# A gated cross-attention block with eight experts: per-head sums turned by transposes, expert tiles written out, norm and routing steps at other places

## The chip, the cores and the metric

The kernel runs on one core of a Trainium2 chip. The metric is the device time of one execution in microseconds (us); lower is better. The engines are named as the profile names them: PE (matrix multiply; PEld is its weight load), DVE (vector), ACT (scalar), POOL (general purpose), SP (the queue that issues most transfers). A lower granted clock of PE shows in the column PEclk as a share of full speed.

## What is computed

32 sequences of 100 tokens with 128 channels attend to 1444 context tokens of 64 channels, in 16 heads of 8 channels. The result is added to the tokens through a gate, normed, and every token goes to the best two of eight experts. The norm, gelu and sigmoid helpers are left out here.

```python
def reference(x, ctx_512, g_xattn, g_ffn, Wq, Wkv, Wo, wqkv, w1, w2):
    # cross-attention, 16 heads of 8 channels
    Q = (layernorm(x) @ Wq.T).reshape(B, 100, 16, 8)
    K, V = split((ctx_512 @ Wkv.T).reshape(B, 1444, 2, 16, 8))
    attn = softmax(einsum('bqhd,bkhd->bhqk', Q, K) * 8 ** -0.5)
    O = einsum('bhqk,bkhd->bqhd', attn, V).reshape(B, 100, 128)
    x = x + tanh(g_xattn) * (O @ Wo.T)
    # experts: the gate is a small attention over q, k, v of the 8 experts
    h = layernorm(x)
    q, k, v = split(h @ wqkv.T, 3)
    logits = einsum('bsej,bsj->bse', softmax(q[..., :, None] * k[..., None, :]), v)
    top, idx = top_k(logits, 2); scores = softmax(top)
    out = sum over the two chosen e of scores * ((silu(h @ w1a[e].T) * (h @ w1g[e].T)) @ w2[e].T)
    return x + tanh(g_ffn) * out
```

## The kernel before, in words

There is no scheduler: each engine's program is written out by Python loops, and semaphores tie them together. After an opening stage (first norm, Q, the first keys) a loop over the 32 sequences, here called items (`for i in range(B)`), runs twelve macro steps m = 0 to 11 each. A macro step of PE has two score units `scores(i, u)` (u = 2m and 2m+1, four bf16 matmuls each), two product units `product(i, u)` of the step before (probabilities times values, four f32 matmuls on four column groups), and at the places "a", "b" and "c" between them the uses that the table `PLAN` puts there. A use is a piece of work for one of three PSUM banks that are handed out in turn (`lay_out`, banks 4 to 6): `s` (39 per item, a rough score matmul whose row maximum DVE takes, for items ahead), `k` and `v` (keys and values of later items, two banks each), `m` (the maxima turned), `o` and `y` (output of the item before), and per group of four items `n` (the normed rows turned), `r` (their gate logits) and `c` (a count of tokens per expert ahead of each token). `BEFORE` holds, for each use, the use whose bank it takes over, and `freed` names the semaphore that PE waits for until that one is drained. So a bank that is drained late holds up the third use after it, and all that PE has behind that.

ACT does the exponentials (`exps(i, u)`, 800 columns each, into a ring of four), and within a macro step, in this order: `exps(i, 2m)`, the high part of a key piece made in the step before (`high_k`), `exps(i, 2m+1)`, at m = 0 the copy of the item's product sums (`copy_o`), and last the drains of the step's uses in the order a, b, c (`take_k`, `take_v`, `take_turned`, `take_mixed`, `take_spots`). DVE takes the maxima (`take_max`, L926), the output's division and sum (`divide`, `add_y`), and behind each macro step the small steps that `STEPS` lists: l1 to l11 of the second norm (`second_norm`; l11 writes the normed rows, `choice`, L1019 and L1022) and r1 to r30 of the routing (`routing`). POOL splits keys into bf16 parts (`part_k`, twelve pieces of some 0.9 us), spreads Q over heads (`block_q`), takes the norm's root between l6 and l7 (`root`), and issues the scatters of rows to HBM.

The output of an item: PSUM bank 7 holds, per pair of heads, sums and denominators in four blocks of 32 partitions. `copy_o` brings them to SBUF (`o_sum`), `gather` (L1293 to L1301) multiplies them by eight constant 0/1 matrices so that numerators and denominators of all heads stand on 128 partitions, `divide` divides 128x100 by 128x100, and `make_y` multiplies by Wo.

After the loop the tail finishes the last items and the routing, and then 57 expert tiles of 128 rows run: PE turns the rows (`turn_x`), multiplies by w1 of the tile's expert (L1448), by w2 (L1457, two tiles later) and turns the hidden rows (L1466); ACT does silu and copies, DVE the product and the gate, POOL the scatter. The expert's number comes from a table in SBUF into a register (`expert`, L1424), and addresses in the weights are computed from it. `tiles` (L433) writes out the first four tiles, then runs a hardware loop of thirteen rounds of four tiles, in which places in the table and semaphore targets come from registers, then the last tile.

## Time and profile before

| | us |
|---|---|
| median of 3 runs (lowest, highest) | 1462.69 (1460.97, 1465.61) |
| profiled execution, own time | 1461.5 |
| its span | 1459.0 |
| busy PE, DVE, ACT, POOL | 1299.4, 1028.3, 855.8, 573.7 |

The span is what the trace covers; 2.5 us of the execution's own time lie around it. Busy PE says how long some matmul was under way, also one that is waited for, so it is no measure of how much of the array is used.

### The profile page before, as it was taken

The numbers are of one execution on the slowest core, as the hardware profiler recorded it, in microseconds if no ns is written. First come the engines' busy times: TensorE is split into PE (matmuls) and PEld (weight loads), VectorE is DVE, ScalarE is ACT, GpSimd is POOL, SyncE is SP. The second block draws the span as 40 slices with busy tenths as digits, with TensorE's granted clock in tenths as the row PEclk, the third lists the DMA queues.
The fourth block names the chain that finished last, engine by engine and source line by source line (L and its number), as shares of the span: only waits on it lengthen the run. The fifth ranks groups of instructions, "written<-read, shape, count | busy, mean of one in ns | idle before, by whom it ended". The sixth has DMA issues, their size and how long they took to land.

```text
span 1459.0 us, 34795 instructions
## 1 busy us (share of the span) xinstructions
PE 1299.4 (89%) x13120; PEld 792.2 (54%) x13121; DVE 1028.3 (70%) x2250; ACT 855.8 (59%) x1421; POOL 573.7 (39%) x576
## 2 busy tenths in 40 slices
PE   2789999999999999999999999999999997099991
PEld 1235656555655565556556555655566565067771
DVE  6967777787778787877787878777877764333333
ACT  2246667566767675667666666665767565044440
POOL 6044443333544254335343543254326303523331
PEclk9769999999999999999999999999999999599996
DMA  5446665656666666665666666666666554111115
GB/s 118 49 63 86 81 77 77 77 77 77 88 77 77 77 89 77 77 77 89 77 77 77 89 77 77 77 88 77 77 77 89 76 67 148 45 46 49 51 47 144
DMA packets 94802, 114.63 MB, mean 79 GB/s; under 512 B 38420, under 2 KB 63636, under 8 KB 94530
## 3 DMA queue, kind: packets, MB, share of 16 engines
q1 hardware_dynamic: 89250, 104.49, 51.4%
q0 software_dynamic: 5408, 8.15, 2.4%
q8 instruction: 99, 1.62, 0.6%
q14 instruction: 45, 0.37, 0.1%
HBM read 26.09 MB, written 10.30 MB: 25 GB/s over the span
## 4 chain that ended last, share of the span: by engine, by line
PE 74%; DVE 14%; issue 5%; DMA 2%; POOL 2%; ACT 2%; SPq 1%; DVEq 0%; ACTq 0%; POOLq 0%
PE ps L1397 18%; PE ps L1286 17%; PE ps L1383 17%; DVE maxes L926 6%; PE ps L1448 5%; PE ps L1275 4%; PE ps L1299 4%; PE ps L1264 4%; DVE choice L1019 2%; POOL sorted_rows L581 2%; PE ps L1457 1%; DVE v_ones L1220 1%; DVE xn L893 1%; SPq L545 1%; ACT v_ones L846 1%
## 5 line engine op out<-in xcount | busy, mean ns | idle before, releaser
L926 DVE TENSOR_REDUCE maxes<-ps 128x1 f32<-128x482 f32 (+3 forms) x1248 | 748.7, 648 | 170.6 <-PE ps L1286 166.3
L779 ACT ACTIVATE probs<-ps 128x800 f32<-128x800 f32 (+1 forms) x768 | 613.9, 839 | 261.2 <-PE ps L1383 255.8
L1286 PE MATMUL ps<-k_hi,q_block 128*128 128x482 bf16 (+3 forms) x1248 | 412.2, 384 | 28.3 <-DVE maxes L926 25.8
L1383 PE MATMUL ps<-q_stack,k_stack 98*128 98x200 bf16 (+1 forms) x3072 | 363.3, 252 | 1.7 <-ACT probs L779 1.5
L1397 PE MATMUL ps<-probs,v_ones 128*32 128x200 f32 x6144 | 348.1, 343 | 4.5 <-issue 4.5
L1383 PEld LDWEIGHTS ps<-q_stack,k_stack 98*128 98x128 bf16 (+1 forms) x3072 | 271.7, 102 | 97.3 <-issue 44.2
L605 POOL TENSOR_TENSOR k_mid<-k_full,k_hi 128x361 bf16<-128x361 f32 x128 | 113.1, 883 | 509.6 <-ACT k_hi L705 498.3
L1397 PEld LDWEIGHTS ps<-probs,v_ones 128*32 128x32 f32 x6144 | 161.7, 109 | 160.1 <-issue 73.2
L1286 PEld LDWEIGHTS ps<-k_hi,q_block 128*128 128x128 bf16 (+1 forms) x1248 | 111.0, 100 | 178.3 <-DVE maxes L926 102.0
L610 POOL TENSOR_TENSOR k_lo<-k_rest,k_mid 128x361 bf16<-128x361 f32 x128 | 112.5, 879 | 10.1
L607 POOL TENSOR_TENSOR k_rest<-k_full,k_hi 128x361 f32<-128x361 f32 x128 | 112.2, 876 | 0.0
L594 POOL TENSOR_TENSOR q_block<-q_part,hmask 128x1600 bf16<-128x1600 bf16 x32 | 92.0, 2875 | 37.9 <-PE ps L1286 37.8
L696 ACT ACTIVATE k_full<-ps 128x722 f32<-128x722 f32 (+1 forms) x84 | 50.7, 628 | 79.5 <-PE ps L1264 55.3
L581 POOL DMA_INDIRECT expert_out<-v_ones,t_dest x57 | 55.2, 968 | 106.1 <-DVE v_ones L1225 102.5
L581 POOL DMA_INDIRECT sorted_rows<-choice,place x64 | 64.0, 1000 | 75.0 <-DVE place L1130 48.5
L718 ACT ACTIVATE v_ones<-ps 128x256 f32<-128x256 f32 (+1 forms) x128 | 50.0, 434 | 71.7 <-PE ps L1275 71.7
L1448 PE MATMUL ps<-k_stack,v_ones 128*128 x228 | 83.3, 489 | 7.8 <-DVE v_ones L1220 5.1
L1220 DVE TENSOR_TENSOR v_ones<-v_ones,ps 128x352 f32<-128x352 f32 x57 | 29.7, 521 | 62.8 <-ACT v_ones L846 62.8
L1264 PE MATMUL ps<-ctx,wk 64*128 64x361 f32 x256 | 58.9, 531 | 16.2 <-DMA ctx<-in_ctx_t 7.5
L1275 PE MATMUL ps<-wv,ctx 64*128 64x128 f32 (+1 forms) x768 | 61.7, 293 | 3.5 <-DVE maxes L926 1.8
L1275 PEld LDWEIGHTS ps<-wv,ctx 64*128 64x128 f32 (+1 forms) x768 | 48.1, 184 | 24.5 <-DVE maxes L926 18.8
L846 ACT ACTIVATE v_ones<-ps 128x352 f32<-128x352 f32 x57 | 26.4, 463 | 53.4 <-PE ps L1448 53.4
(143 smaller groups left out, 966.6 us busy)
## 6 DMA issues: line engine op xcount, KB each, us to landing
k_stack<-k_hi SPq DMA_DIRECT2D x96, 361.0 KB, 8.7
k_stack<-k_mid SPq DMA_DIRECT2D x64, 361.0 KB, 14.9
ctx<-in_ctx_t SPq DMA_DIRECT2D x64, 180.5 KB, 3.3
k_stack<-k_lo SPq DMA_DIRECT2D x32, 361.0 KB, 17.2
q_stack<-q_part SPq DMA_DIRECT2D x384, 12.5 KB
v_ones<-sorted_rows SPq DMA_DIRECT2D x57, 65.0 KB, 1.8
k_stack<-expert_out SPq DMA_DIRECT2D x16, 200.0 KB
k_stack<-in_w_t SPq DMA_DIRECT2D x1, 2816.0 KB, 9.5
```

The source lines that it names most:

```text
L581: pool.indirect_dma_start(dst, bass.IndirectOffsetOnAxis(ap=where, axis=0), src, None) \
L605: pool.tensor_tensor(k_mid[:, par, of], k_full[:, of], k_hi[:, par, of], ALU.subtract) \
L607: pool.tensor_tensor(k_rest[:, of], k_full[:, of], k_hi[:, par, of], ALU.subtract) \
L610: pool.tensor_tensor(k_lo[:, par, of], k_rest[:, of], k_mid[:, par, of], ALU.subtract) \
L779: act.activation(probs[0:r, u % 4, :].rearrange("p (a n) -> p a n", a=2), ps[0:r, 2 * (u % 2):2 * (u % 2) + 2, 0:CT], ACT.Exp).then_inc(ex ...
L926: dve.tensor_reduce(maxes[0:r, b % 2, t, c:c + 1], ps[0:r, BANKS["s", b, n][0], 0:CH[c]], AX.X, ALU.max).then_inc(sm_taken, 1)
L1264: mm = pe.matmul(ps[:, banks[h], 0:QUARTER], wk[half, :], ctx[half, b % 2, c * QUARTER:(c + 1) * QUARTER], start=True, stop=True)
L1275: mm = pe.matmul(ps[0:r, banks[h], at_:at_ + D], ctx[rows, b % 2, t * 128:t * 128 + r], wv[rows, :], start=True, stop=True)
L1286: pe.matmul(ps[0:r, BANKS["s", b, n][0], 0:CH[c]], rows, k_hi[:, b % 2, CO[c]:CO[c] + CH[c]], start=True, stop=True).then_inc(sm_made, 1)
L1383: mm = pe.matmul(ps[0:r, 2 * (u % 2) + n // 2, (n % 2) * PW:(n % 2 + 1) * PW], k_stack[0:KROWS, i % 2, hp, at_:at_ + r], q_stack[0:KROWS, ...
L1397: mm = pe.matmul(ps[32 * n:32 * n + 32, OB, half * PW:(half + 1) * PW], v_ones[:, i % 2, t, 4 * half + n, :], probs[:, u % 4, n * PW:(n + ...
L1448: mm = pe.matmul(ps[:, 2 * par + n, 0:F], t_x[:, par, :], w1[:, bass.ds(e * (2 * F) + n * F, F)], start=True, stop=True)
```

## The change

The output's `gather` goes. `turn_sums` turns the four 100-column blocks of `o_sum` by four transposes instead, so that queries stand on partitions; the division there is a reciprocal of 100x16 and two products of 100x64 (`o_head`). A new use `z` at (m = 2, "a") turns `o_head` back by one transpose (`turn_heads`), ACT copies it to `o_norm` (`take_heads`) in the drains of macro step 2, and `y` goes on as before. The `o` bank is free when DVE has read it, the `z` bank when ACT has copied it. Two constants of 256 KB each, `pnum` and `pden`, are not loaded any more. In the tables: l1 to l6 stand at m = 7 to 9 in twos (before: m = 4 to 9), l7 to l11 at m = 0, 0, 1, 1, 2 of the next item (before: m = 11 and 0 to 3), `n` at m = 4 and `r` at m = 6 (before 5 and 7), and `c` at (m = 0, "b") of the following item (before: m = 11, "a"). The last two groups' own steps keep their places. The expert stage is written out tile by tile with constant places and targets, and the register with a tile's expert is loaded once, right behind the w1 matmuls of the tile before it.

```diff
+            put(i, 2, "a", ("z", i - 1, 0))
...
-            for m, names in enumerate((["l1"], ["l2"], ["l3"], ["l4"], ["l5"], ["l6"]), 4):
+            for m, names in ((7, ["l1", "l2"]), (8, ["l3", "l4"]), (9, ["l5", "l6"])):
...
-            put(at + 1, 5, "a", ("n", g, 0))
+            put(at + 1, 4, "a", ("n", g, 0))
...
-            put(at + 2, 11, "a", ("c", g, 0))
+            put(last, 0, "b", ("c", g, 0))
...
             elif kind == "o":
+                eng.wait_ge(oh_ready, b + 1)
+            elif kind == "z":
                 eng.wait_ge(on_ready, b + 1)
...
-        def tiles(eng, body, lag=0):
-            values = {}
-            for s in range(PEEL):
-                body(s, s // SLOTS, s % SLOTS, s, values)
-            with eng.Fori(0, (TILES - 1 - PEEL) // SLOTS) as it:
...
+        def tiles(body, lag=0):
+            for s in range(TILES + lag):
+                body(s, s // SLOTS, s % SLOTS)
...
+            def take_heads(b):
+                act.wait_ge(oh_turned, b + 1)
+                if b >= 1:
+                    act.wait_ge(y_made, b)
+                act.activation(o_norm[:], ps[:, BANKS["z", b, 0][0], 0:NQ], ACT.Copy).then_inc(on_ready, 1)
...
             def divide(b):
-                dve.reciprocal(den_inv[:], ps[:, bank, 0:NQ]).then_inc(inv_ready, 1)
+                dve.reciprocal(inv, bank[:, :, :, :, 2 * HD]).then_inc(inv_ready, 1)
                 dve.wait_ge(inv_ready, b + 1)
...
-                dve.tensor_tensor(o_norm[:], ps[:, bank, 128:128 + NQ], den_inv[:], ALU.mult).then_inc(on_ready, 1)
+                for u in (0, 1):
+                    last = dve.tensor_tensor(to[:, :, u], bank[:, :, u, :, u * HD:(u + 1) * HD],
+                                             inv[:, :, u].unsqueeze(3).to_broadcast([NQ, 2, 4, HD]), ALU.mult)
+                last.then_inc(oh_ready, 1)
...
-            def gather(b):
-                for pick_, at_ in ((pden, 0), (pnum, 128)):
-                    for n in range(4):
-                        mm = pe.matmul(ps[:, bank, at_:at_ + NQ], pick_[:, n, :], o_sum[:, n * NQ:(n + 1) * NQ],
+            def turn_sums(b):
+                for n in range(4):
+                    mm = pe.transpose(ps[0:NQ, BANKS["o", b, 0][0], n * 128:(n + 1) * 128],
+                                      o_sum[:, n * NQ:(n + 1) * NQ], idn[:])
                 mm.then_inc(nd_made, 1)
+            def turn_heads(b):
+                pe.wait_ge(oh_ready, b + 1)
+                pe.transpose(ps[:, BANKS["z", b, 0][0], 0:NQ], o_head[:], idn[0:NQ, 0:NQ]).then_inc(oh_turned, 1)
...
-                    e = expert(values, s, step)
+                    e = experts[s]
                     pe.wait_ge(t_x_ready, s + 1)
...
                     mm.then_inc(t_h_made, 1)
+                    if s + 1 < TILES:
+                        load_expert(s + 1)
```

First place: PE in macro steps 1 and 2 of an item, from the output's sums to the third `s` of step 2, with the semaphores that are waited for. 128x200 from `q_stack` is a score unit, 32x200 a product unit, 128x482 and 128x480 are `s`. Before:

```order
L1299 MATMUL ps<-o_sum,pden 128x100 [waits o_copied,sm_taken]
L1299 MATMUL ps<-o_sum,pden 128x100 x3
L1299 MATMUL ps<-o_sum,pnum 128x100 x4
...
L1286 MATMUL ps<-k_hi,q_block 128x482 [waits sm_taken]
L1383 MATMUL ps<-q_stack,k_stack 128x200 [waits exp_done]
L1383 MATMUL ps<-q_stack,k_stack 128x200 x3
L1286 MATMUL ps<-k_hi,q_block 128x480 [waits on_ready]
L1383 MATMUL ps<-q_stack,k_stack 128x200 [waits exp_done]
L1383 MATMUL ps<-q_stack,k_stack 128x200 x3
L1286 MATMUL ps<-k_hi,q_block 128x482 [waits sm_taken] x2
```

And with the change:

```order
L1287 MATMUL ps<-idn,o_sum 100x128 [waits o_copied,sm_taken]
L1287 MATMUL ps<-idn,o_sum 100x128 x3
...
L1377 MATMUL ps<-q_stack,k_stack 128x200 [waits exp_done]
L1377 MATMUL ps<-q_stack,k_stack 128x200 x3
L1293 MATMUL ps<-idn,o_head 128x100 [waits oh_ready]
L1276 MATMUL ps<-k_hi,q_block 128x480 [waits sm_taken]
L1377 MATMUL ps<-q_stack,k_stack 128x200 [waits exp_done]
L1377 MATMUL ps<-q_stack,k_stack 128x200 x3
L1276 MATMUL ps<-k_hi,q_block 128x482 [waits sm_taken]
L1276 MATMUL ps<-k_hi,q_block 128x482 [waits on_ready]
```

Eight matmuls became four transposes, one transpose came in ahead of the first `s` of step 2, and it is now the third `s` there that waits for `on_ready`, which ACT signals and no longer DVE.

Second place: DVE around l11 in the item behind a group. `maxes` are the row maxima, `xs` the output's sum, `stats` its statistics, `choice` is l11. Before:

```order
L951 RECIPROCAL den_inv<-ps 128x100
L955 TENSOR_TENSOR o_norm<-ps,den_inv 128x100
L926 TENSOR_REDUCE maxes<-ps 128x1 x2
L1009 TENSOR_SCALAR ln<-ln 100x4
L926 TENSOR_REDUCE maxes<-ps 128x1 x3
L1012 TENSOR_TENSOR ln<-ln 100x4
L961 SCALAR_TENSOR_TENSOR xs<-ps,g_tanh,xs 100x128
L906 BN_STATS stats<-xs 100x6
L926 TENSOR_REDUCE maxes<-ps 128x1 x3
L1019 TENSOR_SCALAR choice<-xs,ln 100x2x128 x4
L1022 COPY choice<-packed 100x8
```

And with the change:

```order
L938 RECIPROCAL den_inv<-ps 100x16
L943 TENSOR_TENSOR o_head<-ps,den_inv 100x8x8 x2
L910 TENSOR_REDUCE maxes<-ps 128x1 x2
L999 TENSOR_SCALAR ln<-ln 100x4
L1002 TENSOR_TENSOR ln<-ln 100x4
L910 TENSOR_REDUCE maxes<-ps 128x1 x3
L1009 TENSOR_SCALAR choice<-xs,ln 100x2x128 x4
L1012 COPY choice<-packed 100x8
L951 SCALAR_TENSOR_TENSOR xs<-ps,g_tanh,xs 100x128
L890 BN_STATS stats<-xs 100x6
L910 TENSOR_REDUCE maxes<-ps 128x1 x13
```

l11 moved ahead of the output's sum and of three maxima, from the end of step 3 to the end of step 2.

Third place: PE in macro step 4 of the same item, where `n` (from `choice`) stands now. Before, `n` stood a step later, and the three `s` of step 4 waited for keys and maxima alone:

```order
L1383 MATMUL ps<-q_stack,k_stack 128x200 [waits exp_done]
L1383 MATMUL ps<-q_stack,k_stack 128x200 x3
L1286 MATMUL ps<-k_hi,q_block 128x480 [waits k_taken]
L1286 MATMUL ps<-k_hi,q_block 128x482 [waits k_taken]
L1286 MATMUL ps<-k_hi,q_block 128x482 [waits sm_taken]
```

And with the change:

```order
L1303 MATMUL ps<-idn,choice 128x100 [waits norm_ready,k_taken]
L1303 MATMUL ps<-idn,choice 128x100 x3
L1377 MATMUL ps<-q_stack,k_stack 128x200 [waits exp_done]
L1377 MATMUL ps<-q_stack,k_stack 128x200 x3
L1276 MATMUL ps<-k_hi,q_block 128x480 [waits k_taken]
L1276 MATMUL ps<-k_hi,q_block 128x482 [waits sm_taken]
L1276 MATMUL ps<-k_hi,q_block 128x482 [waits x2_ready]
```

`n` came in between the two score units, and the third `s` of the step now waits until ACT has copied `n` out.

## Rows read from the trace of the kernel before

**Rows 1.** The page's part 4: shares of the span by engine on the last-ending chain.

```profile
PE 74%; DVE 14%; issue 5%; DMA 2%; POOL 2%; ACT 2%; SPq 1%; DVEq 0%; ACTq 0%; POOLq 0%
```

**Rows 2.** Busy time by stretch, the item loop: us, PE, PEld, DVE, ACT, POOL, PEclk, DMA, GB/s.

```profile
237.00:1190.00 953.00, 918.12 (x10107) 552.79 (x10105) 752.19 (x1526) 634.23 (x953) 393.32 (x392) 0.98 0.62 80
```

**Rows 3.** The same view, sum over ten items that hold no l11, `r` or `c`.

```profile
sum 337.46, PE 335.22 PEld 202.78 DVE 265.81 ACT 237.36 POOL 175.10; mean PE 33.52 PEld 20.28 DVE 26.58 ACT 23.74 POOL 17.51
```

**Rows 4.** The same view, sum over the seven items that hold l11, `n` and `r`.

```profile
sum 285.13, PE 260.64 PEld 154.50 DVE 216.84 ACT 173.33 POOL 89.44; mean PE 37.23 PEld 22.07 DVE 30.98 ACT 24.76 POOL 12.78
```

**Rows 5.** Timeline of a plain item, steps 1 and 2: start, us, engine, line, what [idle before].

```profile
522.30 1.06 PE L1299 MATMUL ps<-o_sum,pden 128*128 128x100 f32 x8
...
524.08 0.37 PE L1286 MATMUL ps<-k_hi,q_block 128*128 128x482 bf16 x1
...
525.41 0.51 PE L1383 MATMUL ps<-q_stack,k_stack 98*128 98x200 bf16 x4
...
525.96 1.56 ACT L779 ACTIVATE probs<-ps 128x800 f32<-128x800 f32 x2 [2.62 <-PE ps L1383]
...
526.55 0.10 PEld L1286 LDWEIGHTS ps<-k_hi,q_block 128*128 128x128 bf16 x1 [0.23 <-DVE maxes L926]
...
527.70 0.33 PEld L1264 LDWEIGHTS ps<-ctx,wk 64*128 64x128 f32 x4 [0.34 <-DVE maxes L926]
```

**Rows 6.** Groups by line, expert stage: ACT's copy of 128 columns; count | busy us, mean ns.

```profile
L830 ACT ACTIVATE v_ones<-ps 128x128 f32<-128x128 f32 x46 | 12.6, 274 | 0.0
```

**Rows 7.** Timeline of an item that holds l11, steps 3 to 7.

```profile
563.35 0.35 DVE L961 SCALAR_TENSOR_TENSOR xs<-ps,g_tanh,xs 100x128 f32<-100x128 f32 x1 [1.40 <-PE ps L1305]
...
564.61 0.87 POOL L605 TENSOR_TENSOR k_mid<-k_full,k_hi 128x361 bf16<-128x361 f32 x1 [12.11 <-ACT k_hi L705]
...
565.65 0.77 ACT L696 ACTIVATE k_full<-ps 128x722 f32<-128x722 f32 x1 [0.39 <-PE ps L1264]
...
566.53 3.59 DVE L1019 TENSOR_SCALAR choice<-xs,ln 100x256 f32<-100x256 f32 x4
...
567.04 0.81 ACT L705 ACTIVATE k_hi<-k_full 128x722 bf16<-128x722 f32 x1
...
571.49 1.15 PE L1286 MATMUL ps<-k_hi,q_block 128*128 128x480 bf16 x2 [2.94 <-DVE maxes L926]
...
574.99 0.49 ACT L747 ACTIVATE x_turned<-ps 128x400 f32<-128x400 f32 x1
...
580.24 0.81 PE L1318 MATMUL ps<-wr,x_turned 128*100 128x24 f32 x8
```

**Rows 8.** Busy time by stretch: behind the hole of that item, and around another hole.

```profile
572.00:576.00 4.00, 4.00 (x27) 2.07 (x26) 2.36 (x5) 1.22 (x2) 3.17 (x4) 0.50 0.40 42
610.00:620.00 10.00, 8.11 (x92) 4.57 (x90) 7.72 (x18) 4.94 (x7) 8.07 (x9) 1.00 0.48 52
```

**Rows 9.** Timeline, l11 of the eighth group (three items), where POOL runs no `part_k`.

```profile
1216.66 1.18 DVE L1019 TENSOR_SCALAR choice<-xs,ln 100x256 f32<-100x256 f32 x3
```

**Rows 10.** Timeline of PE, the count `c` of one group (its second part).

```profile
1061.35 1.04 PE L1330 MATMUL ps<-count,packed 100*128 100x32 f32 x8
```

**Rows 11.** Busy time by stretch: first looped tile's w1 matmuls to the last tile's.

```profile
1286.51:1423.04 136.53, 129.22 (x728) 97.21 (x728) 52.12 (x209) 60.93 (x208) 50.32 (x52) 1.00 0.17 49
```

**Rows 12.** Timeline of PE, one tile of the written-out four at the stage's start.

```profile
1281.71 1.35 PE L1448 MATMUL ps<-k_stack,v_ones 128*128 x4
...
1283.57 0.49 PE L1466 MATMUL ps<-idn,v_ones 128*128 128x128 f32 x3
1283.89 0.27 PE L1434 MATMUL ps<-idn,v_ones 128*128 128x128 f32 x1
1284.01 1.35 PE L1448 MATMUL ps<-k_stack,v_ones 128*128 x4
```

**Rows 13.** Groups by line, the stretch of rows 11: w1's weight loads and their idle time.

```profile
L1448 PEld LDWEIGHTS ps<-k_stack,v_ones 128*128 128x128 f32 x209 | 35.5, 189 | 27.6 <-issue 16.6
```

**Rows 14.** Timeline of POOL: its first key split, behind the constants.

```profile
20.67 0.86 POOL L605 TENSOR_TENSOR k_mid<-k_full,k_hi 128x361 bf16<-128x361 f32 x1 [11.36 <-DMA g_in<-in_g_f]
```

More of the change, by code:

```diff
@@ L130, in schedule @@
         if g < A_LAST:
[L131 removed]
+            for m, names in ((7, ["l1", "l2"]), (8, ["l3", "l4"]), (9, ["l5", "l6"])):
                 then(at, m, g, *names)
[L133 to L134 removed]
+            for m, names in enumerate((["l7", "l8"], ["l9", "l10"], ["l11"])):
                 then(at + 1, m, g, *names)
[L136 to L137 removed]
+            put(at + 1, 4, "a", ("n", g, 0))
+            put(at + 1, 6, "a", ("r", g, 0))
             for m, name in ((8, "r1"), (9, "r2"), (10, "r3"), (11, "r4")):
@@ L798, in _ @@
                                 take_v(b, n)
+                            elif kind == "z":
+                                take_heads(b)
                             elif kind == "n":
@@ L814, in _ @@
             for kind, b, n in TAIL:
-                if kind == "n":
+                if kind == "z":
+                    take_heads(b)
+                elif kind == "n":
                     take_turned(b)
@@ L854, in act_tile @@
                         .then_inc(t_turn_ready, 1)
-            tiles(act, act_tile, lag=1)
+            tiles(act_tile, lag=1)
         @block.vector
@@ L1211, in take_dest, with dve_tile @@
                 dve.tensor_copy(t_dest[:, slot:slot + 1], t_row[:, slot, D + 1:D + 2]).then_inc(t_dest_ready, 1)
-            def dve_tile(s, turn, slot, step, values):
+            def dve_tile(s, turn, slot):
                 par = slot % 2
-                if not isinstance(s, int) or s < TILES:
+                if s < TILES:
                     take_dest(s, turn, slot)
                     dve.wait_ge(t_silu_done, s + 1)
-                    if not isinstance(s, int) or s >= 2:
+                    if s >= 2:
                         dve.wait_ge(t_turned, s - 1)
@@ L1346, in make @@
                 elif kind == "o":
-                    gather(b)
+                    turn_sums(b)
+                elif kind == "z":
+                    turn_heads(b)
                 elif kind == "y":
@@ L1450, in pe_tile @@
                     mm.then_inc(t_h_made, 1)
-                if not isinstance(s, int) or s >= 2:
-                    e = expert(values, s - 2, step - 2)
+                    if s + 1 < TILES:
+                        load_expert(s + 1)
+                if s >= 2:
+                    e = experts.pop(s - 2)
                     pe.wait_ge(t_turn_ready, s - 1)
-                    if not isinstance(s, int) or s >= 3:
+                    if s >= 3:
                         pe.wait_ge(t_y_ready, s - 2)
@@ L1468, in pe_tile @@
                     mm.then_inc(t_turned, 1)
-            tiles(pe, pe_tile, lag=2)
+            tiles(pe_tile, lag=2)
 _OUT = (B, NQ, D)
```

117 lines of the change are left out of this document (46 added, 71 removed).

## The prediction

> **What bounds the kernel now.** First read the chain of waits [rows 1]: PE carries 74% of it, DVE 14%. A share over stages with different limits decides nothing, so next come stretches. In the item loop PE is busy 918 of 953 us [rows 2]. Items without l11, `r` or `c` take 337.46 us for ten, 33.75 each, with PE busy 33.52 of them [rows 3]: there the time is PE's, and only less PE work or fewer holes can shorten it. The seven items with l11, `n` and `r` take 285.13 us, 40.73 each, with PE busy 37.23 [rows 4]: 3.5 us idle per item, and busy time that is too long for the work. The timelines [rows 5, 7] say where. In the expert stage 52 tiles take 136.53 us, 2.626 each [rows 11]. So three places count: the output's turn in 30 items, l11 in seven, the period of 52 tiles. Measured beside no change, some 0.3% (4.4 us) can be told apart. The sum is made on the profiled execution, 1461.5 us, which lies 1.2 below the median of the runs, 1462.69.
>
> **(a) The gather, 30 items in the loop.** Eight matmuls start at 522.30 and the next `s` at 524.08 [rows 5]: 1.78 us. Four transposes take their place. In the expert stage three begin at 1283.57, a fourth at 1283.89, and the next work at 1284.01 [rows 12]: 0.32 + 0.12 = 0.44. That frees 1.34; `z` takes 0.12 back. But the drain goes from DVE to ACT. The third `s` of step 2 will wait until ACT has copied `o_norm`, and ACT has both exponentials of the step ahead of that copy. Before, the first score unit starts at 525.41, the exponentials at 525.96 (0.55 later, idle 2.62 us for PE's scores) and take 1.56 [rows 5]. Now the unit starts 1.34 earlier, at 524.07; the exponentials run from 524.62 to 526.18; the copy (0.27 for 128 columns, [rows 6]) ends at 526.45, and PE goes on at some 526.50. Before, that same `s` began at 526.55 [rows 5]. So the freed time turns into a hole of about 1.4 us in front of it, and 0.05 is left. Behind it, the keys' weight load had waited 0.34 us for DVE's maxima [rows 5], which will be done earlier; I take 0.10 of it. Together −0.15 per item, −4.5 us. Bounds: if maxima that are late now come in time at both places, −0.4 (0.23 covered twice by the hole, and 0.34); if ACT is late by one more copy, +0.3. That is −12 to +9. The division is shorter on DVE, which is not waited for here: nothing.
>
> **(b) Item 31 and the tail.** There no `s` stands behind `z`, so the shorter turn counts: −1.3, and I take −1.5 with the lighter division; 0 to −3.
>
> **(c) l11, seven items.** Before, l11 runs at 566.53 for 3.59 us [rows 7], while POOL splits keys from 564.61 on; the same operation takes 1.18 us for three items without such a split beside it [rows 9], 0.39 each. PE waits 2.94 us for maxima that stand behind l11 [rows 7], and right behind that hole the granted clock is 0.50 [rows 8], the lower of its two levels. Now l11 stands at the end of step 2, where POOL idles (12.11 us up to 564.61, [rows 7]). There it costs 4 x 0.39 = 1.6 and a small copy (0.35 at most, as `add_y`'s): 1.6 to 1.95 us. DVE had 1.40 us idle ahead of `add_y` there [rows 7], and its division got shorter, so `add_y` moves little, and the hole and the slow clock go. What comes new: `n` at step 4 waits for `take_k`, which ends at 565.65 + 0.77 = 566.42 [rows 7], some 0.35 later than PE comes there; `n` itself is 0.44 as the transposes above. Its copy is queued behind exponentials: ACT's `high_k` ends at 567.04 + 0.81 = 567.85, one exponential of 0.78 follows (half of [rows 5]), then the copy of 0.49 [rows 7], to 569.12. PE gets to the `s` that waits for it at 566.42 + 0.44, a score unit of 0.51, and two `s` of 0.2 to 0.37 each: 567.8 to 568.1. So a new hole of 1.0 to 1.4; I take 1.4. `r` is 0.81 [rows 7] and runs where it also ran. An item: 33.75 + 0.35 + 0.44 + 1.4 + 0.81 = 36.75 against 40.73. That is −4.0 each, **−28 us**. Bounds: if l11 only comes off the 2.94 hole and 1 us is given back, −2 each (−14); with neither new hole nor wait, −5.5 (−38).
>
> **(d) The count `c`** is the same 1.04 us [rows 10], at another place; its bank holds up the last `s` of step 0 by one copy behind an exponential, 0.2 us in seven places: +1.4, 0 to +3. The moved l1 to l10 go to DVE's idle time (26.58 busy of 33.75, [rows 3]); in twos they delay a maximum by one small step: nothing, up to +2.
>
> **(e) The expert stage.** In the loop the weight loads of w1 are idle 27.6 us, 16.6 of it "issue" [rows 13], which no wait explains: 0.32 per tile. In the four tiles that are written out already, one's w1 matmuls start at 1281.71, the next at 1284.01 [rows 12]: 2.30. So 52 x (2.626 − 2.30) = **−17 us**, and the two views agree. Bounds −13 (0.25 per tile) to −19 (all of the PE stretch that is idle and half of that overlap). A much longer program must be fetched. The unrolled item loop shows a stretch where PE is busy 8.11 of 10 us without a lower clock [rows 8]: a hole of 1.9. A few hundred instructions more could bring one or two such, +2 to +4, inside the bounds. [...]
>
> **(f) The start.** 512 KB less are loaded; at the 80 GB/s of the loop [rows 2] that is at most 6.5 us of transfer. POOL's first split waits 11.36 us for a constant [rows 14]. But earlier splits only run beside other DVE work, as l11 shows what that costs. I take 0, with −6.5 and +2.5 as ends.
>
> **Sum:** −4.5 − 1.5 − 28 + 1.4 − 17 = −49.6; 1461.5 − 49.6 = 1411.9, and on the median's scale **1413 us**.
>
> **Rivals.** *A, the gather's saving is real:* ACT's copy is not what ends last, because PE reaches that `s` later than I work out. Then 1.34 − 0.12 per item is kept, 1.07 more than my 0.15: 30 x 1.07 = 32 less, 1381 us. For it: PE is busy 33.52 of 33.75, so saved PE work should count. Against: the order puts the copy behind both exponentials. Chance 0.12. *B, tiles bound elsewhere:* PE is busy 129.22 of the 136.53 us [rows 11]; if only those 7.3 us of idleness can go, since the rest is waited for at the scatter or the weights, the stage gives −7 and the time is 1423. Against: [rows 12]. Chance 0.12. *C, l11 gives half:* `add_y` behind it comes late and `y`'s bank with it, −2 each: 14 more, 1427. Chance 0.10. *D, slower:* the new hole of 1.4 us in front of the third `s` of step 2 lowers the clock, as the 2.94 us hole did: 4 us at 0.50 [rows 8] hold back 2.0 us of work. In 30 items and behind the seven holes at step 4, 37 x 2.0 = 74 us: 1413 + 74 = 1487, slower than before by 24. It decides somewhere between a hole of 1.9 us, behind which the clock stayed at 1.00 [rows 8], and 2.94; 1.4 lies below both. [...] Chance 0.03. *E:* the parts undo each other, within 0.3%: 0.02.
>
> **How the numbers follow.** The forecast has 0.61. The likeliest case's own range, with the bounds of (a), (c) and (e) taken as independent (some 10, 12 and 4), is 1397 to 1430. B and C lie in it; both together, or C with the bad end of (a), reach 1437. Down, half of A's extra saving gives 1397, and three quarters 1389. So 1388 to 1437; A in full, D and E stay out. Faster by over 0.3% is all but D and E: 0.95; same 0.02; slower 0.03.
>
> **What would show it.** (a): a hole of some 1.4 us ahead of the third `s` of step 2, released by ACT's `take_heads`, plain items at 33.6; A would show 32.5. (c): l11 in some 1.6 us, items of 36 to 37 us, clock 1.00, a hole at step 4 behind `take_turned`. (e): a period of 2.30 without "issue" ahead of w1; B shows waits in its place. D shows a lower clock in plain items. Plain items over 34 us or tiles over 2.5 make the prediction wrong.

## The result and the profile after

The change takes 1420.99 us in the median of four runs (1419.63 to 1424.66), beside 1464.15 us for the kernel before on the same chip: a ratio of 0.971 with a 95% interval of 0.968 to 0.974, a gain of 43 us. The forecast was 1413 us and a gain of 50. In a later set the same kernel took 1420.21 us (five runs, 1414.20 to 1425.36; ratio 0.9701, 0.9677 to 0.9725). The profiled execution is the longest of the first four: own time 1424.66 us against 1461.5 before, so the two traces differ by 37 us. Its span and the chain of waits, from the page:

```profile
span 1422.8 us, 33598 instructions
...
PE 74%; DVE 10%; issue 6%; ACT 4%; DMA 2%; POOL 2%; SPq 1%; ACTq 0%; POOLq 0%; DVEq 0%
```

Beside [rows 1], DVE lost 4 points of the chain and ACT won 2. Where, the busy time by stretch tells. The first line below is the sum over the ten items that answer to [rows 3], the second over the seven with l11 [rows 4], the third the stretch of the 52 tiles [rows 11].

```profile
sum 338.48, PE 324.51 PEld 190.55 DVE 259.04 ACT 238.82 POOL 175.74; mean PE 32.45 PEld 19.06 DVE 25.90 ACT 23.88 POOL 17.57
...
sum 258.93, PE 239.97 PEld 139.45 DVE 197.60 ACT 173.66 POOL 88.56; mean PE 34.28 PEld 19.92 DVE 28.23 ACT 24.81 POOL 12.65
...
1266.11:1387.45 121.34, 120.41 (x730) 96.60 (x729) 55.68 (x209) 61.04 (x208) 50.34 (x52) 1.00 0.20 57
```

Ten plain items hold 10.7 us less PE work and yet take 1.0 us longer (two of them are 1.4 and 1.6 us longer than their like, with holes of 1.29 and 1.25 us of a kind that is told below; the others take 33.40 to 33.67 us). The l11 items give 26.2 us, the tiles 15.2: those two are the gain. The whole difference of the two traces, from the start of one stretch to that of the next, is 36.2 us:

| stretch | before | after | difference |
|---|---|---|---|
| start to the first turn of `o_sum` | 131.1 | 133.6 | +2.5 |
| seven items with l11 | 285.1 | 258.9 | −26.2 |
| six items behind those | 214.3 | 221.4 | +7.1 |
| sixteen other items | 544.6 | 543.5 | −1.1 |
| the last two of the loop | 55.0 | 52.7 | −2.2 |
| last turn to the first tile | 45.9 | 45.6 | −0.3 |
| first to last tile's w1 matmuls | 147.0 | 131.7 | −15.3 |
| the end | 36.0 | 35.4 | −0.6 |

The timeline of the item that answers to [rows 5] shows what became of the shorter turn:

```profile
522.09 0.60 PE L1287 MATMUL ps<-idn,o_sum 128*100 128x128 f32 x4
522.53 0.37 PE L1276 MATMUL ps<-k_hi,q_block 128*128 128x482 bf16 x1
...
524.20 0.25 PE L1293 MATMUL ps<-idn,o_head 100*128 100x100 f32 x1
524.29 0.37 PE L1276 MATMUL ps<-k_hi,q_block 128*128 128x480 bf16 x1
524.40 1.56 ACT L762 ACTIVATE probs<-ps 128x800 f32<-128x800 f32 x2 [1.27 <-PE ps L1377]
...
525.85 0.26 ACT L723 ACTIVATE o_norm<-ps 128x100 f32<-128x100 f32 x1
526.17 0.38 PE L1276 MATMUL ps<-k_hi,q_block 128*128 128x482 bf16 x1 [0.96 <-ACT o_norm L723]
```

The turn takes 0.44 us (522.09 to 522.53) in place of 1.78. Then the third `s` of step 2 stands still for 0.96 us, until ACT's copy, which begins only when both exponentials are through. From the sums to that `s` it is 4.08 us, 4.25 before. Over the loop this one wait, the view of the line says, comes to 28.8 us in 30 items.

The item of l11, as in [rows 7]:

```profile
560.96 1.38 DVE L1009 TENSOR_SCALAR choice<-xs,ln 100x256 f32<-100x256 f32 x4
...
562.25 0.17 DVE L1012 COPY choice<-packed 100x8 f32<-100x8 f32 x1
...
563.02 0.35 DVE L951 SCALAR_TENSOR_TENSOR xs<-ps,g_tanh,xs 100x128 f32<-100x128 f32 x1 [0.61 <-PE ps L1297]
...
564.35 0.87 POOL L589 TENSOR_TENSOR k_mid<-k_full,k_hi 128x361 bf16<-128x361 f32 x1 [11.88 <-ACT k_hi L682]
...
566.15 0.56 PE L1303 MATMUL ps<-idn,choice 100*128 100x100 f32 x4 [0.21 <-ACT k_full L673]
...
568.12 0.51 ACT L730 ACTIVATE x_turned<-ps 128x400 f32<-128x400 f32 x1
568.69 0.38 PE L1276 MATMUL ps<-k_hi,q_block 128*128 128x482 bf16 x1 [1.23 <-ACT x_turned L730]
```

l11 and its copy now take 1.46 us (560.96 to 562.42) where they had 3.59 and a copy, because they end 1.9 us before POOL's first split. The 2.94 us hole is gone and with it the lower clock: 1.00 in all seven items. In its place stand 0.21 us ahead of `n` and 1.23 us ahead of the `s` whose bank `n` had.

The expert tiles run as the four that were written out before [rows 12], 2.29 us from w1 to w1:

```profile
1284.24 0.49 PE L1463 MATMUL ps<-idn,v_ones 128*128 128x128 f32 x3
1284.57 0.27 PE L1429 MATMUL ps<-idn,v_ones 128*128 128x128 f32 x1
1284.68 1.35 PE L1443 MATMUL ps<-k_stack,v_ones 128*128 x4
...
1286.97 0.46 PE L1443 MATMUL ps<-k_stack,v_ones 128*128 x1
```

Two things went the other way. In the items behind l11 (36.02 us where undisturbed, 35.37 before), DVE's routing steps meet a PE that is early: the reduction `route` delays the maxima, and an `s` waits for them right behind the turn.

```profile
592.63 0.60 PE L1287 MATMUL ps<-idn,o_sum 128*100 128x128 f32 x4
592.82 0.42 DVE L1063 TENSOR_REDUCE route<-outer 100x32 f32<-100x256 f32 x1
593.15 1.22 DVE L910 TENSOR_REDUCE maxes<-ps 128x1 f32<-128x482 f32 x2
593.86 0.38 PE L1276 MATMUL ps<-k_hi,q_block 128*128 128x482 bf16 x1 [0.63 <-DVE maxes L910]
```

And at the start POOL's key splits begin at 19.62 us instead of 20.67 [rows 14], in the middle of the first norm on DVE. Its small steps, 0.2 us each without a split beside them, take up to 0.8, and the first normed rows begin at 24.21 us, where before they began at 20.67 (1.1 us of that is x, whose last statistics also begin later, at 18.3 us instead of 17.2):

```profile
19.51 0.21 DVE L861 SCALAR_TENSOR_TENSOR tmp<-tmp,stats 100x32 f32<-100x32 f32 x1
19.62 0.86 POOL L589 TENSOR_TENSOR k_mid<-k_full,k_hi 128x361 bf16<-128x361 f32 x1 [10.30 <-DMA g_in<-in_g_f]
19.75 0.80 DVE L862 TENSOR_TENSOR tmp<-tmp,stats 100x32 f32<-100x32 f32 x1
...
24.21 7.28 DVE L877 TENSOR_SCALAR xn<-xs,mean,rstd 100x128 f32<-100x128 f32 x12
```

### The profile page after: what moved, and what is told of

It is laid out like the page before. It is cut to its first block, busy times and chain, and to the rows that moved or that the text cites. A ratio compares the mean times of both kernels' runs of the same rounds, so it can differ in the third digit from the quotient of the medians.

```text
span 1422.8 us, 33598 instructions
## 1 busy us (share of the span) xinstructions
PE 1246.7 (88%) x12768; PEld 748.5 (53%) x12768; DVE 998.8 (70%) x2282; ACT 859.8 (60%) x1460; POOL 572.9 (40%) x576
## 4 chain that ended last, share of the span: by engine, by line
PE 74%; DVE 10%; issue 6%; ACT 4%; DMA 2%; POOL 2%; SPq 1%; ACTq 0%; POOLq 0%; DVEq 0%
PE ps L1391 20%; PE ps L1276 18%; PE ps L1377 17%; DVE maxes L910 5%; PE ps L1443 4%; PE ps L1265 4%; PE ps L1254 4%; PE ps L1454 2%; ACT probs L762 2%; POOL sorted_rows L565 2%; PE ps L1463 1%; SPq L529 1%; DMA xs<-in_x 1%; DMA expert_out<-v_ones,t_dest 1%; DVE xn L877 1%
## 5 line engine op out<-in xcount | busy, mean ns | idle before, releaser
L1276 PE MATMUL ps<-k_hi,q_block 128*128 128x482 bf16 (+3 forms) x1248 | 412.8, 382 | 47.3 <-ACT o_norm L723 28.8
L1377 PE MATMUL ps<-q_stack,k_stack 98*128 98x200 bf16 (+1 forms) x3072 | 359.7, 251 | 4.1 <-issue 3.4
L1391 PE MATMUL ps<-probs,v_ones 128*32 128x200 f32 x6144 | 343.5, 340 | 4.3 <-issue 4.3
L673 ACT ACTIVATE k_full<-ps 128x361 f32<-128x361 f32 (+1 forms) x88 | 50.9, 607 | 104.2 <-PE ps L1254 80.5
L578 POOL TENSOR_TENSOR q_block<-q_part,hmask 128x1600 bf16<-128x1600 bf16 x32 | 91.9, 2872 | 22.3 <-PE ps L1276 18.5
L1443 PE MATMUL ps<-k_stack,v_ones 128*128 x228 | 79.3, 472 | 0.0
L1265 PEld LDWEIGHTS ps<-wv,ctx 64*128 64x128 f32 (+1 forms) x768 | 48.7, 185 | 26.2 <-DVE maxes L910 22.9
L1454 PEld LDWEIGHTS ps<-k_stack,v_ones 128*128 128x128 f32 x342 | 46.4, 191 | 16.4 <-issue 6.5
```

The lines of the kernel that those rows point to most:

```text
L1265: mm = pe.matmul(ps[0:r, banks[h], at_:at_ + D], ctx[rows, b % 2, t * 128:t * 128 + r], wv[rows, :], start=True, stop=True)
L1276: pe.matmul(ps[0:r, BANKS["s", b, n][0], 0:CH[c]], rows, k_hi[:, b % 2, CO[c]:CO[c] + CH[c]], start=True, stop=True).then_inc(sm_made, 1)
L1377: mm = pe.matmul(ps[0:r, 2 * (u % 2) + n // 2, (n % 2) * PW:(n % 2 + 1) * PW], k_stack[0:KROWS, i % 2, hp, at_:at_ + r], q_stack[0:KROWS, ...
L1391: mm = pe.matmul(ps[32 * n:32 * n + 32, OB, half * PW:(half + 1) * PW], v_ones[:, i % 2, t, 4 * half + n, :], probs[:, u % 4, n * PW:(n + ...
L1443: mm = pe.matmul(ps[:, 2 * par + n, 0:F], t_x[:, par, :], w1[:, bass.ds(e * (2 * F) + n * F, F)], start=True, stop=True)
```

## The experiments

The theory: two parts of the change pay, l11's place and the written-out tiles; the transposes' 1.2 us per item went into the wait for ACT's copy; `n`'s place costs some of what l11's gives. The rivals stand in each expectation. Ratios are to the kernel before, run beside each set; the change itself has 0.971 (0.968 to 0.974).

**Without the first part.** `turn_sums`, `z` and the new division are taken back to `gather` and the division on DVE, with their constants; the rest is the change.

```diff
-            put(i, 2, "a", ("z", i - 1, 0))
...
-                    turn_sums(b)
-                elif kind == "z":
-                    turn_heads(b)
+                    gather(b)
```

> The change without its first part: the eight gather matmuls, the division on DVE and the two 256 KB constants stay as in the kernel before; tables and expert tiles as in the change. Theory (the time that PE saved by the transposes went into the wait for ACT's copy, 0.96 us in front of the third s of step 2): plain items 33.6 to 33.7 us, some 0.1 to 0.3 longer than the change's, +3 to +9 over the loop; the start is 2.5 us shorter, if it is the missing constants that moved it. Together 1420 to 1428 us. Rival (the transposes' 1.2 us per item did count, and something else in the item got dearer): plain items about 34.6 us, 1450 to 1457 us.

1426.03 us, ratio 0.9723 (0.9706 to 0.9739). The ten plain items take 341.02 us, and undisturbed ones 33.7 to 33.9 where the change has 33.40 to 33.59:

```profile
sum 341.02, PE 337.14 PEld 203.51 DVE 262.28 ACT 237.41 POOL 176.06; mean PE 33.71 PEld 20.35 DVE 26.23 ACT 23.74 POOL 17.61
```

So the whole first part is worth 5 to 6 us by the medians and 2 to 3 by the ratios, whose intervals overlap: it is small, and its size is not shown. The rival, 30 us or more, falls. PE has 12.6 us less to do in these ten items and gets 2.5 of it. Items behind l11 take 35.64 here and 36.02 in the change: there the part costs 0.4. The start is 1.9 us shorter than in the change's trace.

**ACT's copy ahead of the second exponential.** One instruction of ACT at another place in its queue:

```diff
                     late = []
+                    if m == 2 and i >= 1:
+                        take_heads(i - 1)
                     exps(i, 2 * m + 1)
...
-                            elif kind == "z":
-                                take_heads(b)
```

> The change with one instruction of ACT moved: in step 2 the copy of o_norm stands between the step's two exponentials instead of behind both. Theory (the hole of 0.96 us is there because the copy is queued behind the second exponential): the copy ends some 0.8 us earlier, the hole falls to 0 to 0.2, plain items to 32.7 to 32.9 us, 30 items give 20 to 26 us: 1396 to 1402 us. Rival 1 (the maxima on DVE end last as soon as the copy is out of the way): about half of it, plain items 33.1 to 33.3, 1407 to 1413 us. Rival 2 (the second exponential, 0.27 us later, holds up the products behind it): plain items stay at 33.5 or more, 1418 to 1426 us.

1405.15 us in the median, 1395.76 in the shortest of five (the profiled one), ratio 0.9582 (0.9565 to 0.96). The hole falls from 0.96 to 0.23 us, and the ten plain items from 338.48 to 329.96:

```profile
546.93 0.25 ACT L723 ACTIVATE o_norm<-ps 128x100 f32<-128x100 f32 x1
547.07 0.85 ACT L762 ACTIVATE probs<-ps 128x800 f32<-128x800 f32 x1
...
547.24 0.38 PE L1276 MATMUL ps<-k_hi,q_block 128*128 128x482 bf16 x1 [0.23 <-ACT o_norm L723]
```

```profile
sum 329.96, PE 324.28 PEld 190.16 DVE 258.40 ACT 238.83 POOL 175.67; mean PE 32.43 PEld 19.02 DVE 25.84 ACT 23.88 POOL 17.57
```

An undisturbed item takes 32.65 to 32.86 us, as the theory has it, and the line's waits come to 6.9 us in place of 28.8. That the place in ACT's queue made the hole is shown. The median gained 16 of the 20 to 26 us; the four runs that are 6 to 11 us longer than the profiled one left no trace, and holes in PE's stream as those below are a candidate that is not shown here.

**The tables of the kernel before**, with the turn and the tiles of the change:

```diff
-            for m, names in ((7, ["l1", "l2"]), (8, ["l3", "l4"]), (9, ["l5", "l6"])):
+            for m, names in enumerate((["l1"], ["l2"], ["l3"], ["l4"], ["l5"], ["l6"]), 4):
...
-            put(at + 1, 4, "a", ("n", g, 0))
-            put(at + 1, 6, "a", ("r", g, 0))
+            put(at + 1, 5, "a", ("n", g, 0))
+            put(at + 1, 7, "a", ("r", g, 0))
...
-            put(last, 0, "b", ("c", g, 0))
+            put(at + 2, 11, "a", ("c", g, 0))
```

> The change with the table places of the kernel before: l1 to l6 one per step from step 4, l11 at the end of step 3, n at step 5, r at step 7, c at step 11. Theory (the places of l11 and n alone took the 2.9 us hole and the lower clock out of the seven l11 items): these items are back at 40 to 41.5 us with the hole in front of step 4's s, +24 to +28; c at its old place gives 0.65 in six items back, -4. Together 1440 to 1447 us. Rival (the lighter division and the turn already relieve DVE, so that l11 no longer holds up the maxima): l11 items at 37 to 38 us, 1420 to 1428 us.

1446.71 us, ratio 0.9857 (0.9835 to 0.9879). The seven items are back at 284.24 us, with l11 beside POOL's splits and the old hole behind it:

```profile
571.07 3.67 DVE L1010 TENSOR_SCALAR choice<-xs,ln 100x256 f32<-100x256 f32 x4
...
574.66 0.83 DVE L1013 COPY choice<-packed 100x8 f32<-100x8 f32 x1
...
576.10 0.38 PE L1277 MATMUL ps<-k_hi,q_block 128*128 128x480 bf16 x1 [3.01 <-DVE maxes L911]
```

The lighter division does not relieve DVE enough; the places do it.

**The hardware loop of the kernel before**, with all else as in the change (the tiles' functions of the kernel before, in `tiles` and the five engines):

```diff
-            for s in range(TILES + lag):
-                body(s, s // SLOTS, s % SLOTS)
+            for s in range(PEEL):
+                body(s, s // SLOTS, s % SLOTS, s, values)
+            with eng.Fori(0, (TILES - 1 - PEEL) // SLOTS) as it:
...
```

> The change with the hardware loop of the kernel before for the expert tiles. Theory (register work and loads of the looped tiles cost 0.33 us per tile, less some 2 us of fetch holes that came with the written-out code): 52 tiles in 136 to 137 us instead of 121.3, 1434 to 1438 us. Rival (fetch holes in the item loop come from the longer program as a whole, and go with it): the item loop gets 5 to 8 us shorter, 1427 to 1432 us.

1439.52 us, ratio 0.9817 (0.9801 to 0.9832), 19 us over the change and 1.5 over the expected range. The first and the last tile's w1 matmuls are 146.5 us apart, 131.7 in the change and 147.0 before; the 52 looped tiles take 136.7, as expected. w1's weight loads have their idle time in "issue" again, as in [rows 13]:

```profile
L1470 PEld LDWEIGHTS ps<-k_stack,v_ones 128*128 128x128 f32 x204 | 34.6, 189 | 27.1 <-issue 16.3
```

The item loop is not shorter by it (1208.3 us to the last turn, 1210.1 in the change's trace, its two longest holes of the kind "issue" in the same items); the rival falls. The run brings back the loop, its register work and its branches together, so it doesn't say which of them costs the time.

**The constants kept, though nobody reads them.**

```diff
+                             (pnum[:], pick_num), (pden[:], pick_den),
```

> The change, but the two 256 KB constants are still loaded (nothing reads them). Theory (without them POOL's key splits start 1 us earlier, into the first norm's small steps on DVE, and the queries come later by it): the first transposes of o_sum start at 131 to 132 us instead of 133.6, 1418 to 1420 us. Rival (the start is set by when x lands, which varies from run to run by as much): 132.5 to 133.6, no difference beyond 1 us.

1416.90 us, ratio 0.9671 (0.9655 to 0.9688). This one is not settled by its own trace. POOL's splits start at 22.06 us, behind the norm's small steps, which take 0.2 us again; but in this execution x landed late (its last statistics began at 18.5 us; 17.2 before, 18.3 in the change), and the first turn came at 133.3. Measured from those last statistics, the first turn comes 113.9 to 114.8 us later in the three traces with the constants (before, the first experiment and this one), and 114.9 to 116.3 in the six without, up to the run with `n` and `r` back. The two ranges all but touch, and their means are 1.0 us apart. Of the 2.5 us some 1 is thus put down to POOL's earlier start, the rest to when x happened to land; neither is shown beyond these traces.

**c back at its place.**

```diff
-            put(last, 0, "b", ("c", g, 0))
+            put(at + 2, 11, "a", ("c", g, 0))
```

> The change, with the count c back at step 11, ahead of the step's s. Theory (at step 0 its bank holds up the last s of the step until ACT has copied it behind an exponential, 0.65 us per group in six groups): items two behind a group at 35.4 instead of 36.0 us, -4: 1416 to 1418 us. Rival (the extra 0.65 us comes from the other moved steps, DVE's pairs or the z): they stay at 36.0, 1420 to 1422.

1417.43 us, ratio 0.9675 (0.9659 to 0.9692). The items behind l11 take 35.75 to 35.79 us undisturbed: 0.27 of the 0.65 us was `c`, the rest stays. That rest is the hole behind the turn, which the old gather does not have (35.64 there, with `c` at its new place). Both halves of the expectation were half right.

**POOL's splits behind the first normed rows.**

```diff
             pool.wait_ge(cleared, 8)
+            pool.wait_ge(xn_ready, 3)
             part_k(0, 0)
```

> The change, with one wait added on POOL: its first key split starts only when DVE has written the first twelve normed sequences. Theory (the splits slow DVE's many short norm steps most, 0.2 to 0.8 us each): norm and the first twelve rows take 4 to 6 us less, later DVE steps give half of it back, the first transposes of o_sum start at 130 to 132 us, 1417 to 1420 us. Rival (contention only moves to the query splits, and POOL's chain to the first queries gets longer by the wait): 134 to 140 us there, 1421 to 1428 us.

1418.30 us, ratio 0.968 (0.966 to 0.9701). The twelve first rows take 3.25 us (20.25 to 23.50) where they took 7.28 and, before, 10.55. The first turn is at 131.2 us, 114.5 behind the last statistics: about 1 us better than without. The rest is given back later, where four rows beside POOL's last splits and its spreading of Q take 7.46 us, 1.10 in the change.

**n and r back, l11 early.**

```diff
-            put(at + 1, 4, "a", ("n", g, 0))
-            put(at + 1, 6, "a", ("r", g, 0))
+            put(at + 1, 5, "a", ("n", g, 0))
+            put(at + 1, 7, "a", ("r", g, 0))
```

> The change, with n back at step 5 and r at step 7, and l11 left at the end of step 2. Theory (l11's place alone takes the 2.9 us hole and the lower clock away; n at step 4 makes the new hole of 1.22 us in front of the step's third s, and 0.21 in front of itself): items that hold l11 at 35.3 to 35.8 us instead of 36.97, -8 to -12: 1409 to 1413 us. Rival (n early matters, or at step 5 it makes as long a hole there): 36.7 to 37.5 us, 1419 to 1425 us.

1409.42 us, ratio 0.9616 (0.9591 to 0.964). An undisturbed l11 item takes 34.97 us, 2.0 less than in the change, and no `s` waits for `x_turned` any more. Sum of the seven, of which three are 4.6 us longer together than that, with holes in PE's stream of 0.70 and 2.13 us that end in "issue":

```profile
sum 249.41, PE 236.90 PEld 138.99 DVE 196.39 ACT 174.42 POOL 88.66; mean PE 33.84 PEld 19.86 DVE 28.06 ACT 24.92 POOL 12.67
```

So the moves of l1 to l11 carry the gain (40.3 to 34.97 per item), and the move of `n` and `r` takes 2.0 of it back.

**All four repairs together, and the change once more beside it.** The edits are those of the early copy, of `n` and `r`, of `c` and of POOL's wait.

> The change with four edits at once: o_norm's copy between step 2's exponentials (-0.74 per item in 30 items, -22), n and r back at steps 5 and 7 (-2.0 in seven items, -14), c back at step 11 (-0.25 in six, -1.5), POOL's first key split behind the first twelve normed rows (-1 at the start). Theory (the four holes are independent of each other): plain items 32.84, l11 items 34.2, 1421 - 38 = 1383, and 1380 to 1388 us. Rival (with the holes gone DVE's maxima set the pace of steps 1 to 5): a third of it is lost there, 1392 to 1398 us.

> The change once more, unaltered, on the chip of the run beside it. Theory (the 4 us that single repairs of 1 to 1.5 us gained beyond their holes are fetch holes, which differ from run to run): median 1416 to 1421 us, single runs up to 6 us apart, with the waits for ACT's o_norm copy and for n's copy at 28.7 and 8.5 us as before. Rival (the change's first runs were typical, and the repairs are worth 4 us each): 1420 to 1424.

All four: 1397.43 us (1393.17 to 1400.12), ratio 0.9533 (0.9511 to 0.9556); the change: 1420.21, ratio 0.9701. It is the fastest version found, 23 us under the change and 67 under the kernel before. Yet 1383 had been expected, and the rival's reason is not it: undisturbed plain items take 32.66 and 32.84 us and l11 items 34.24, exactly the sum of the single repairs. What is missing stands in disturbed items. Five take 37.9 to 39.0 us, each with a hole in PE's stream that ends in nothing but "issue" and the lower clock behind it (0.50 for 3.4 us, in one for 6.8); over the loop the items lie 29 us above their undisturbed lengths, 7 in the trace of the change once more. The first of the five holes, and the stretch behind it:

```profile
412.42 0.36 PE L1392 MATMUL ps<-probs,v_ones 128*32 128x200 f32 x1
415.58 0.88 PE L1392 MATMUL ps<-probs,v_ones 128*32 128x200 f32 x15 [2.80 <-issue]
```

```profile
417.10:420.40 3.30, 3.30 (x24) 1.40 (x22) 2.25 (x4) 1.67 (x2) 0.71 (x1) 0.51 0.00 0
```

Such holes over 0.3 us add up to 15.5 us in the loop of this trace, 8.7 in the change's, 5.4 in that of the change once more (1414.20 us, the shortest of its five), 6.0 in the early copy's and 4.6 in that of the kernel before. In the change repeated the waits are 28.8 and 8.6 us again, but the single runs are 11 us apart, where 6 had been expected, and its median lies in the range of both theories: it does not decide between them.

**PE's program made longer.** To see whether the holes belong to the fetch of instructions, the best version got waits for a semaphore that is already there, on PE ahead of the loop, so that every instruction behind them lies at another place in its 16 KB packet:

```diff
+            for _ in range(256):
+                pe.wait_ge(xn_ready, 1)
             pe.wait_ge(const_in, DMA * 9)
```

The packet's size and what the waits add are in the traces. The queue of instructions, from the page of the best version:

```profile
q8 instruction: 104, 1.70, 0.6%
```

> The kernel with all four repairs (1397 us), and 256 more waits for a semaphore that is already there on PE ahead of the loop, where PE is idle anyway; they make PE's program 8 KB longer, half of one 16 KB instruction packet. In all kernels so far each hole over 0.8 us that ends in nothing but issue in PE's stream begins 0.4 to 2.5 us after such a packet begins, and most lie 13 to 18 us behind the item's first transposes, where the key copies fill the DMA engines. Theory (the fetch is late because it shares the DMA engines with the key copies): the holes again follow a packet and lie 13 to 20 us into their items, but stand in other items than 8, 9, 10, 13, 14, 16 and 17; clean items stay at 32.66, 32.84 and 34.24 us; the loop's sum of them changes by up to 8 us either way, 1388 to 1404 us. Rival (they belong to those items or to the time, whatever PE's program is): the same items, 1395 to 1400 us.

> The same with 128 more waits, 4 KB, a quarter of a packet. Theory: as the run beside it, with the holes in items between those of the kernel without the waits and those of the half packet; 1388 to 1404 us. Rival: items 8, 9, 10, 13, 14, 16 and 17 again, 1395 to 1400 us.

Half a packet: 1424.90 us (1413.78 to 1434.63), ratio 0.9739 (0.9713 to 0.9766). A quarter: 1400.54, ratio 0.9568 (0.9549 to 0.9587). The first time is a miss of both theories: the waits were not free. PE stands 12.14 us in front of its first `s` (4.99 with a quarter of a packet); without the waits it went on there and stood 3.04 us for maxima, three `s` later. The first turn comes at 142.8 us, 133.0 without them, with the lower clock for 75 us of the opening instead of 65 (with a quarter it comes at 136.4, again with 65); why the other five runs are up to 21 us longer than the profiled one stays open. From the records of PE and of the instruction queue, holes over 1.5 us of the loop; the packet's start is counted from the start of the hole:

```
kernel         at us   hole   item   behind the item's turn   packet began, took
all four       412.8   2.80     8          13.4                -0.48, 1.62
all four       452.1   1.87     9          13.8                -1.81, 1.87
all four       489.9   2.76    10          13.0                -0.43, 1.68
all four       703.5   1.74    16          16.4                -1.35, 1.78
all four       742.1   1.64    17          17.0                -1.50, 1.75
half packet    155.8   3.25     0          13.0                -0.61, 1.90
half packet    192.6   1.58     1          13.4                -1.94, 1.85
half packet    334.3   1.71     5          17.3                -1.43, 1.88
half packet    908.9   3.04    22          13.0                -0.51, 1.71
half packet    981.0   2.06    24          14.5                -1.38, 1.72
half packet   1159.9   2.95    29          15.6                -0.27, 1.75
quarter        186.9   1.98     1          16.5                -1.16, 1.84
quarter        693.6   2.37    16          14.0                -1.15, 1.80
quarter        730.9   1.52    17          14.2                -2.07, 1.87
quarter        766.7   2.69    18          13.4                -0.75, 1.67
quarter        977.8   1.60    24          17.3                -1.63, 1.88
```

With half a packet none of the old items is left, with a quarter 16 and 17 come back, which the theory had not expected, 2 to 3 us earlier in the item; in the two traces of the unaltered change the two longest holes stand in the same items, 9 and 10, at the same places. So the items go with PE's program. The place in the item stays within 13 to 17 us behind the turn, where the key copies end and those of the queries follow (around the hole at 459 us of the change's trace the DMA engines are busy 0.96 of the time). The packets of the table take 1.6 to 1.9 us, the shortest of the loop 0.9, and every hole of the table ends 3.1 to 3.9 us behind the start of its packet.

That the holes belong to instruction packets is thus shown. That the key copies make them is argued from the place alone, as no run moved the copies, and a slow packet is not enough: of 40 packets in the loop of the change's trace that take over 1.4 us, six have a hole of more than 0.3 us behind them, of the 51 faster ones none.

## Why the prediction was right, point by point, and where its sizes were off

- **(a) The gather.** The mechanism held: the shorter turn ran into ACT's queue, the third `s` of step 2 waits for the copy, released by `take_heads`. The hole is 0.96 us, not 1.4, because PE reached that `s` some 0.3 us later than worked out and the copy ended 0.13 earlier; what this `s` gains hangs on the end of the copy. An undisturbed plain item gains 0.03 to 0.3, forecast 0.15; the early copy shows that 0.74 more lay behind that one place. Rival A, that the saving is kept, fell: with the old gather the kernel is 2 to 6 us slower, not 36. One case was overlooked: in the six items with many routing steps DVE's maxima come too late for a PE that is early, and the part costs 0.4 there, +2.3 us in all.
- **(b) Item 31 and the tail.** −1.5 was the forecast; the last two items of the loop gave 2.2, the stretch behind them 0.3.
- **(c) l11.** −28 forecast, −26.2 measured: 36.96 us per item against 36.75. Of its terms, the new hole was 1.23 (taken: 1.4) and `n`'s wait 0.21 (0.35). With these, and the plain item at its undisturbed 33.58, the sum would give 36.3, so that it came so near is partly luck: 0.7 us are in none of its terms. Some 0.6 of that is longer busy time of PE (34.26 us, 33.70 with `n` and `r` back), and no wait shows why. That the lower clock goes with the 2.94 us hole is so in all seven items: 0.50 for 3.4 or 6.8 us behind it in the trace before, 1.00 throughout in the change's. Rival C fell. What the forecast did not ask is whether `n` and `r` had to move: with them at their old places the same l11 gives 2.0 us more per item.
- **(d) c.** Forecast +1.4; putting it back gives 0.27 in six items, 1.6.
- **(e) The tiles.** −17 forecast, −15.2 measured. The period is 2.29 us in 45 of the 52 looped tiles, as forecast; five others are 0.2 to 0.6 us longer, 2.2 together, each 1.8 to 2.5 us behind the start of an instruction packet. The −17 less the one or two holes that (e) allowed for, −13 to −15, was nearer: eight packets of q8 begin in that stretch, and five of them cost something. Over the whole program q8 brings 104 packets, 99 before. In the stretch of the looped tiles before, it brought one, and the extra time lies on all four tiles of a round (2.77, 2.73, 2.63 and 2.39 us). The 0.32 us of "issue" per looped tile did go, but what made it was not separated. Rival B fell.
- **(f) The start** is the term that was mis-sized, 0 in place of +2.5, the end of its range. POOL's earlier splits cost some 1 us, as far as the traces tell; the rest is x, whose last statistics began 1.1 us later in that execution.
- **Rival D** fell: with a hole of 0.96 us in each plain item the granted clock is 1.00. In the tiles it is 1.00 too, with four transposes in each 2.29 us. In the fourteen traces the clock is granted as 0.50 or 1.00, with nothing between. The reason given against D, a length between 1.9 and 2.94 us at which the clock decides, does not hold, though: it fell behind shorter holes and stayed behind longer ones, as the last section tells.

The 7 to 8 us between forecast and median are thus about 1 at the start, 2 in (c), 2 in (e), 2 in the items behind l11, and holes of the kind "issue" in the item loop, for which the sum had no term (4.6 us before, 8.7 and 5.4 in the two traces of the change). In the profiled run, which is 4 us over the median, two of over 2 us have 3.4 us of lower clock behind each; in the second trace none has.

## What to carry to other kernels

A use that is drained by another engine than before inherits that engine's queue: count what stands ahead of the drain there before counting the matmuls saved, since here one ACT instruction at the wrong side of an exponential held back 0.74 us in each of 30 items, 22 us (16 in the medians). A step that an engine does beside a neighbour that slows it (DVE beside POOL: four rows of l11 in 3.59 us, 1.38 without a split beside them) is cheap at another time; move that step alone and leave the uses behind it where their bank has time, as `n` had. And when PE waits for nothing else any more, look at where its instruction packets fall: the holes behind them were 15.5 us of the loop with all four repairs.

## What was not expected of the hardware

In straight code PE stood for up to 3.25 us behind the start of an instruction packet (table above, half packet), and such holes were most where PE waits least: 4.6 us in the loop of the kernel before, 4.8 to 9.1 in the traces of the change and of its variants by one step, 13.7 to 18.5 in the three with all four repairs. Whether the lower clock follows does not go by the hole's length alone. Behind one of 1.64 us (at 742 us, all four repairs) it was 0.50, behind the one of 3.25 us (at 156 us, half packet) it stayed at 1.00. A nearer pair, at the same place of the same item: behind one of 2.20 us in the change the clock fell, behind one of 2.42 us in the kernel with the old loop it stayed at 1.00. The two stretches, of the change behind the hole and of the old loop around it:

```profile
458.72 0.53 PE L1391 MATMUL ps<-probs,v_ones 128*32 128x200 f32 x4
461.46 0.87 PE L1391 MATMUL ps<-probs,v_ones 128*32 128x200 f32 x11 [2.20 <-issue]
```

```profile
462.90:466.20 3.30, 3.30 (x25) 1.47 (x22) 2.49 (x5) 1.67 (x2) 1.45 (x2) 0.50 0.00 0
```

```profile
459.00:470.00 11.00, 8.58 (x95) 4.96 (x95) 7.40 (x16) 5.27 (x9) 8.46 (x8) 1.00 0.34 33
```

What else decides it was not tried.
